# Wide score pieces on paired PSUM banks for the last four query tiles, two banks for transpositions, and a prologue whose maxima are taken over the partitions by TensorE

## The chip, the cores and the metric

The kernel runs on one core of a Trainium2 chip. The metric is the device time of one execution in microseconds. In what follows PE is TensorE, DVE is VectorE, ACT is ScalarE, POOL is GpSimd and SP is the engine that issues most DMAs.

## The reference, cut to what matters

`x` is (2, 2048, 512), the bias is (16, 2048, 2048), all in float32. One attention layer with 16 heads of 64, one shared key and value head, a null key and value, a causal mask and an additive bias:

```python
xn = layernorm(x, g_in)
q = (xn @ Wq) * 64 ** -0.5          # (2, 16, 2048, 64)
k, v = split(xn @ Wkv)              # (2, 2048, 64) each, with the null key and value ahead of them
sim = q @ k.T + bias                # (2, 16, 2048, 2049)
sim = where(causal_mask or not mask, -huge, sim)
out = softmax(sim) @ v
return x + layernorm(out @ Wo, g_out)
```

## The kernel before

**Tiles and rows.** The 2048 queries are 16 tiles t of 128. A tile has 32 rows, one for each head and batch (row = 32 t + 2 head + batch). Row work in tile t covers (t + 1) * 128 keys, so late tiles are the costly ones. All matrix products are float16 products in which an operand is split into a high part (taken by ACT) and a low part (the rest, taken by DVE, function `low`, L1054).

**The steps of a row.** PE makes scores in PSUM in *pieces* of up to 512 columns (`scores`, L808 and L810, two products a piece). DVE adds the bias to each piece, negates it and keeps the running minimum (`add_bias`, L1294); a row of tiles 12 to 15 has four pieces. The second and later adds of a row read the minimum of the one before and so wait for it. ACT takes the exponential of the whole row (L958). P is then transposed in *groups* of four blocks of 128 keys: PE transposes a group (`turn_p`, L820), ACT writes the high part (`p_high`, L908), DVE the low part (`p_low`, L1054), and PE multiplies with v (`times_v`, L844, L846, L848). From tile 8 on the first group of a row goes another way: POOL splits it (L652, L653) and a DMA transposes it. Tiles 12 to 15 thus have three groups a row on PE and one by DMA, and four *steps* a row, one for each group.

**Order.** Every engine runs a fixed order by steps. At step s PE does `turn_p(s + 3)`, the score pieces planned there (from tile 8 on those that DVE adds at step s + 1), `times_v(s)` and its part of the *side units*. ACT does `p_high(s + 3)`, then exponentials (in tiles 12 to 15 one a row, right behind the high part of the row's last group), then side units. DVE does its adds, then `p_low(s + 2)` (s + 3 in tiles 0 to 3). Side units (`other`) are the projections of the next tile and the output of the last one: x (transposition of the normalised rows), q, k, v, att, out. DVE takes the low part of the side units of step s - 1 behind the adds of step s.

**PSUM.** There are eight banks of 512 float32. One (`op`) gathers P times v. `sp` has two and `tp` five. From tile 8 on scores turn through three banks (`sp` 0 and 1, `tp` 4), groups through three (`tp` 0 to 2), and side units have `tp` 3. A group's bank comes free when its `p_low` is done, a piece's when its add is done.

**Prologue.** DVE sets the row of ones in `qb` (L1307), makes the mask row (L1150), takes the moments of x and the largest elements of the weights (L1073), scales `wkv32` by `g_in` (L1079), and normalises x. POOL multiplies Wq with the null key meanwhile (`null_product`, L664), then takes the largest values over the partitions with `partition_all_reduce` (`over_partitions`, L658). DVE makes scales of them (L1067 to L1107), POOL a square root (L673). Then ACT and DVE split the weights (L984, L1054), and the prologue units x, q0 to q7, k, v of tile 0 and x of tile 1 follow; the low part of Wv waits for a second `over_partitions` over the null products (`values_low`). A third one serves Wo in tile 0. SP starts the bias loads once Wq has been split and all null products are done, because Wq lies in the bias buffer.

## Time and profile before

| | |
|---|---|
| median of 3 runs | 1923.88 us (1919.78 to 1925.12) |
| profiled execution | 1922.64 us, span 1920.6 us |
| mean granted clock of TensorE | 0.985 |
| busy share PE, DVE, ACT, POOL | 89%, 86%, 73%, 46% |

The first exponential of a tile starts at 70.1 us (tile 0), 114.8, 170.0, 234.1, 306.1 (tile 4), 404.6, 510.3, 621.6, 746.1 (tile 8), 861.2, 982.8, 1113.9, 1253.6 (tile 12), 1405.2, 1565.7 and 1733.8 us (tile 15). These are the stretches used for the windows below. A busy share is an average over stages: the start is a chain of single waits, the end is a pipeline in which PE and DVE are both nearly full. PE's busy time is modelled with overlapping ends, so its pace is better read from the distance between the starts of its instructions.

### The profile page before, as it was taken

To read this page: it belongs to the slowest core of one execution; us is meant where nothing else is said; L and a number is where in the kernel's file an instruction comes from. 1 tells how busy PE (TensorE), PEld (TensorE's weight loads), DVE (VectorE), ACT (ScalarE), POOL (GpSimd) and SP (SyncE) were. 2 spreads that over 40 slices of the span, in tenths; PEclk is the share of its full clock that TensorE was granted. 3 is DMA by queue.
4 is the path that set the end of the run, shared out by engine and by line. 5 is a ranking of instruction groups with operands and counts; after the bars stand their busy time and mean duration, and the time that the engine had idled before them with its cause. 6 is when DMAs were issued, how large, how long until landed. Compare 5 with 4: busy or idle time off the path is not lost.

```text
span 1920.6 us, 60082 instructions
## 1 busy us (share of the span) xinstructions
PE 1718.5 (89%) x22928; PEld 1377.5 (72%) x22928; DVE 1650.0 (86%) x4346; ACT 1393.7 (73%) x2893; POOL 881.8 (46%) x1261
## 2 busy tenths in 40 slices
PE   1689998787988988898999999999999999999997
PEld 1577777676777776677777776776877777787775
DVE  7787787787887988888889899899999898999996
ACT  2486676666776766777777777788788787878784
POOL 2164343231321214767666575564455444446444
PEclk9799999999999999999999999999999999999999
DMA  3132233232232324977788768677567566666662
GB/s 127 35 88 80 77 96 95 62 99 70 88 102 64 111 67 102 192 157 185 169 175 187 161 159 189 152 170 177 147 163 173 140 158 155 164 155 149 179 160 68
DMA packets 324830, 251.96 MB, mean 131 GB/s; under 512 B 276225, under 2 KB 282881, under 8 KB 321538
## 3 DMA queue, kind: packets, MB, share of 16 engines
q1 hardware_dynamic: 322464, 239.39, 50.2%
q10 hardware_dynamic: 2082, 8.73, 2.2%
q8 instruction: 184, 3.01, 0.7%
q14 instruction: 100, 0.82, 0.1%
HBM read 164.18 MB, written 8.39 MB: 90 GB/s over the span
## 4 chain that ended last, share of the span: by engine, by line
PE 40%; DVE 13%; issue 5%; ACT 3%; DMA 2%; POOL 1%; DVEq 0%; POOLq 0%; ACTq 0%
PE tp L820 9%; PE tp L727 8%; DVE ps L1294 6%; PE sp L808 4%; PE sp L810 4%; PE op L844 4%; PE op L846 3%; PE op L848 3%; DVE ptl L1054 3%; PE tp L808 2%; PE tp L810 2%; DVE qa L1054 1%; DMA pt<-hl 1%; ACT ps L958 1%; ACT pth L908 1%
## 5 line engine op out<-in xcount | busy, mean ns | idle before, releaser
L908 ACT ACTIVATE pth<-tp 128x512 f16<-128x512 f32 (+3 forms) x1024 | 518.5, 514 | 258.1 <-PE tp L820 231.4
L1054 DVE SCALAR_TENSOR_TENSOR ptl<-tp,pth 128x512 f16<-128x512 f32 (+3 forms) x1024 | 598.0, 584 | 8.4 <-ACT pth L908 5.0
L820 PE MATMUL tp<-ident,ps 128*128 128x128 f32 x3328 | 549.2, 278 | 26.7 <-ACT ps L958 23.8
L958 ACT ACTIVATE ps<-ps,lifted 128x1152 f32<-128x1152 f32 (+7 forms) x256 | 417.6, 1631 | 8.3
L844 PE MATMUL op<-v,pth 128*128 128x64 f16 x3328 | 394.9, 194 | 29.6 <-DVE ptl L1054 29.0
L844 PEld LDWEIGHTS op<-v,pth 128*128 128x128 f16 x3328 | 308.6, 98 | 145.7 <-DVE ptl L1054 76.0
L820 PEld LDWEIGHTS tp<-ident,ps 128*128 128x128 f32 x3328 | 380.2, 142 | 45.1 <-issue 18.6
L1294 DVE CUSTOM_DVE_ANT_0 ps<-sp,bs,rowmin 128x512 f32<-128x512 f32 (+3 forms) x515 | 340.3, 661 | 81.4 <-PE sp L810 49.3
L1294 DVE CUSTOM_DVE_ANT_0 ps<-sp,bs,nsn 128x512 f32<-128x512 f32 (+3 forms) x470 | 323.5, 689 | 94.9 <-PE sp L810 66.5
L848 PE MATMUL op<-v,ptl 128*128 128x64 f16 x3328 | 392.1, 193 | 0.0
L846 PE MATMUL op<-v,pth 128*128 128x64 f16 x3328 | 391.5, 193 | 0.0
L808 PE MATMUL sp<-k,qa 128*128 128x512 f16 (+3 forms) x985 | 347.9, 353 | 27.1 <-DVE rowmin L1294 26.6
L652 POOL CAST hl<-ps 128x512 f16<-128x512 f32 x256 | 156.5, 611 | 463.7 <-ACT ps L958 463.2
L846 PEld LDWEIGHTS op<-v,pth 128*128 128x128 f16 x3328 | 302.1, 98 | 70.3 <-issue 1.0
L810 PE MATMUL sp<-k,qb 65*128 65x512 f16 (+3 forms) x985 | 349.8, 356 | 0.0
L653 POOL TENSOR_TENSOR hl<-ps,hl 128x512 f16<-128x512 f32 x256 | 297.5, 1162 | 21.1
L848 PEld LDWEIGHTS op<-v,ptl 128*128 128x128 f16 x3328 | 299.7, 98 | 0.0
L958 ACT ACTIVATE ps<-ps,rowmin 128x128 f32<-128x128 f32 (+7 forms) x256 | 197.2, 770 | 1.5 <-DVE rowmin L1294 1.5
L1294 DVE CUSTOM_DVE_ANT_0 ps<-tp,bs,rowmin 128x512 f32<-128x512 f32 (+3 forms) x253 | 155.3, 614 | 13.0 <-DVE rowmin L1294 5.8
L727 PE MATMUL tp<-xth,wqh 128*128 128x256 f16 x512 | 141.8, 277 | 20.2 <-DVE wql L1054 16.6
L727 PE MATMUL tp<-woh,ath 128*128 128x256 f16 (+1 forms) x488 | 137.0, 281 | 19.9 <-DVE atl L1054 19.9
L576 POOL TENSOR_SCALAR_AFFINE_SELECT bs<-bs 128x128 f32<-128x128 f32 x256 | 77.2, 305 | 159.6 <-DMA bs<-in_fside_16xSxS 158.8
(142 smaller groups left out, 3515.3 us busy)
## 6 DMA issues: line engine op xcount, KB each, us to landing
bs<-in_fside_16xSxS SPq DMA_DIRECT2D x16, 1024.0 KB, 5.3
bs<-in_fside_16xSxS SPq DMA_DIRECT2D x16, 960.0 KB, 5.1
bs<-in_fside_16xSxS SPq DMA_DIRECT2D x16, 896.0 KB, 4.7
bs<-in_fside_16xSxS SPq DMA_DIRECT2D x16, 832.0 KB, 5.7
bs<-in_fside_16xSxS SPq DMA_DIRECT2D x16, 768.0 KB, 4.9
bs<-in_fside_16xSxS SPq DMA_DIRECT2D x16, 704.0 KB, 4.7
bs<-in_fside_16xSxS SPq DMA_DIRECT2D x16, 640.0 KB, 4.6
bs<-in_fside_16xSxS SPq DMA_DIRECT2D x16, 576.0 KB, 4.6
```

What stands on the lines that cost most here:

```text
L653: nc.gpsimd.tensor_tensor(low, p, high, ALU.subtract).then_inc(split_ready, 1)
L727: ins = nc.tensor.matmul(dst, a, m, start=i == 0, stop=i == len(pairs) - 1, skip_group_check=True)
L808: nc.tensor.matmul(dst, qa[:, t % 2, h, b, :], k1[:, b, a:e], start=True, stop=False, skip_group_check=True)
L810: nc.tensor.matmul(dst, qb[0:DH + 1, t % 2, h, b, :], k2[0:DH + 1, b, a:e], start=False, stop=True, skip_group_check=True).then_inc(scores ...
L820: ins = nc.tensor.transpose(unit_bank(n)[:, i * P:(i + 1) * P], ps[:, row % ROWS, kb * P:(kb + 1) * P], ident[:, :])
L844: nc.tensor.matmul(dst, ph[:, a], v[:, kb, b, 0, :], start=at == 0 and i == 0, stop=False, skip_group_check=True)
L846: nc.tensor.matmul(dst, ph[:, a], v[:, kb, b, 1, :], start=False, stop=False, skip_group_check=True)
L848: ins = nc.tensor.matmul(dst, pl[:, a], v[:, kb, b, 0, :], start=False, stop=last and kb == keys(step)[-1], skip_group_check=True)
L908: return nc.scalar.activation(dst, src, ACT.Copy, scale=scale)
L958: nc.scalar.activation(ps[:, row % ROWS, 0:(t + 1) * P], ps[:, row % ROWS, 0:(t + 1) * P], ACT.Exp, bias=most, scale=-1.0, accum_out=rsum[ ...
L1054: return nc.vector.scalar_tensor_tensor(out=dst, in0=src, scalar=scale, in1=hi_half, op0=ALU.mult, op1=ALU.subtract)
L1294: nc.vector.tensor_tensor_reduce(ps[:, row % ROWS, a:e], piece_bank(q)[:, 0:e - a], bias_row(t, h, a, e), -1.0, least, ALU.add, ALU.min, r ...
```

## The change

1. **Pieces of up to 1024 columns from tile 12 on.** A row of tiles 12 to 15 has two pieces instead of four; one piece takes a pair of adjacent banks, PE fills it with two or four products per half as before and signals once, DVE adds it with one instruction.
2. **Banks.** All seven banks are one tensor `banks7`. From tile 12 on scores have the pairs 0-1 and 2-3, groups have banks 4 and 5, side units bank 6. The plan by steps for groups is unchanged. The two pieces of a row are made by PE at the first and third step of a row, and added by DVE at its second and fourth.
3. **Prologue.** The first two `over_partitions` are done by PE (transposition of the maxima), DVE (maximum along the row, then a diagonal) and PE (ones times the diagonal). ACT scales `wkv32` behind the evictions of the two x units. DVE normalises x between the second and third weight maximum. POOL sets the row of ones in `qb`, one half behind the null products and the other in tile 0. The null products are done only once Wq and Wk have been split. Moved with them are: the semaphore on which the bias loads wait (it comes with the last null product), the mask row's own semaphore, the x units of tile 1 (from the prologue to the first steps of tile 0), and the normalisation of x of tile 1.
4. **DVE's order in tiles 0 to 7.** The low part of a step's side units comes at the end of that step, ahead of the next step's adds, instead of behind them. From tile 8 on the order is as before.

```diff
@@ constants
-APART, SPARE = TP - 1, TP
+SIDE, SPARE = 6, 2
 WIDE_FROM = 8
+PAIR_FROM = 12
@@ plan
-            for a in range(0, width, CHUNK):
+            size = 2 * CHUNK if tile_of(row) >= PAIR_FROM else CHUNK
+            for a in range(0, width, size):
...
-        number |= {(1, "x", b): len(PROLOGUE) + b for b in range(B)}
...
+            if t == 0:
+                theirs = [(1, "x", b) for b in range(B)] + theirs
...
-        GROUPS = {0: [0, 1, 2, APART, SPARE], APART_FROM: [0, 1, 2, SPARE], WIDE_FROM: [0, 1, 2]}
-        SCORES = {0: [("sp", 0), ("sp", 1)], WIDE_FROM: [("sp", 0), ("sp", 1), ("tp", SPARE)]}
+        GROUPS = {0: [3, 4, 5, SIDE, SPARE], APART_FROM: [3, 4, 5, SPARE], WIDE_FROM: [3, 4, 5], PAIR_FROM: [4, 5]}
+        SCORES = {0: [0, 1], WIDE_FROM: [0, 1, 2], PAIR_FROM: [0, 2]}
@@ POOL
-            for c in range(C - 1):
-                null_product(c)
-            over_partitions(1, 0, 14)
             far = eng.to_reg(-FAR)
             eng.wait_ge(square_ready, 1)
             nc.gpsimd.tensor_tensor(sc[:, 2:3], sc[:, 1:2], powers[:, 0:1], ALU.pow).then_inc(root_ready, 1)
-            eng.wait_ge(root_ready, 1)
-            null_product(C - 1)
-            over_partitions(2, 14, 16)
+            eng.wait_ge(weights_ready, 3)
+            eng.wait_ge(nk_in, 16)
+            for c in range(C):
+                null_product(c)
+            eng.wait_ge(product_ready, C)
+            link(nc.gpsimd.memset(qb[DH:DH + 1, 0, :, :, :], MASK_ONE))
+            stand(eng, ones_ready)
             x_std(1)
...
+                    if t == 0 and r == 12:
+                        eng.wait_ge(bias_ready, heads_done)
+                        nc.gpsimd.memset(qb[DH:DH + 1, 1, :, :, :], MASK_ONE).then_inc(ones_ready, 1)
+                        eng.wait_ge(ones_ready, 2)
@@ PE
-                nc.tensor.matmul(dst, qa[:, t % 2, h, b, :], k1[:, b, a:e], start=True, stop=False,
...
+                for c in range(a, e, CHUNK):
+                    f = min(c + CHUNK, e)
+                    dst = piece_bank(q, c - a, f - a)
+                    nc.tensor.matmul(dst, qa[:, t % 2, h, b, :], k1[:, b, c:f], start=True, stop=False,
+                                     skip_group_check=True)
+                    ins = nc.tensor.matmul(dst, qb[0:DH + 1, t % 2, h, b, :], k2[0:DH + 1, b, c:f], start=False,
+                                           stop=True, skip_group_check=True)
+                ins.then_inc(scores_full, 1)
...
+            def over_partitions(n, a, e):
+                scratch = op[:, :, :].rearrange("p r d -> p (r d)")
+                eng.wait_ge(maxes_ready, n)
+                nc.tensor.transpose(scratch[0:e - a, 0:P], maxes[:, a:e], ident[:, :]).then_inc(turned_maxes, 1)
+                eng.wait_ge(diagonal_ready, n)
+                nc.tensor.matmul(scratch[:, a:e], ones[0:e - a, :], diagonal[0:e - a, 0:e - a], start=True, stop=True,
+                                 skip_group_check=True).then_inc(allmax_ready, 1)
@@ ACT
+            def wkv_scaled():
+                eng.wait_ge(small_in, 16 * 3)
+                eng.wait_ge(wkv_in, 16)
+                for c in range(C):
+                    nc.scalar.activation(wkv32[:, c, :], wkv32[:, c, :], ACT.Copy, scale=gcol[:, c:c + 1]
+                                         ).then_inc(wkv_ready, 1)
@@ DVE
-                for c in range(C):
-                    ins = nc.vector.tensor_scalar(wkv32[:, c, :], wkv32[:, c, :], gcol[:, c:c + 1], None, ALU.mult)
-                link(ins)
+                eng.wait_ge(wkv_ready, C)
...
+            def to_all(n, a, e):
+                scratch = op[:, :, :].rearrange("p r d -> p (r d)")
+                eng.wait_ge(turned_maxes, n)
+                link(nc.vector.tensor_reduce(largest_of[0:e - a, :], scratch[0:e - a, 0:P], AX_X, ALU.max,
+                                             apply_absolute_value=True))
+                nc.vector.tensor_scalar(diagonal[0:e - a, 0:e - a], ident[0:e - a, 0:e - a], largest_of[0:e - a, :],
+                                        None, ALU.mult).then_inc(diagonal_ready, 1)
+                eng.wait_ge(allmax_ready, n)
+                return scratch[:, a:e]
...
-            nc.vector.memset(qb[DH:DH + 1, :, :, :, :], MASK_ONE)
...
-                for e, lo, hi in beside.get(step - 1, []):
-                    if hi == COST[e[1]]:
-                        other(*e)
+                if step > WIDE_STEP:
+                    for e, lo, hi in beside[step - 1]:
+                        if hi == COST[e[1]]:
+                            other(*e)
...
+                if step < WIDE_STEP:
+                    for e, lo, hi in beside[step]:
+                        if hi == COST[e[1]]:
+                            other(*e)
```

## Rows read from the trace of the kernel before

**Rows 1.** Busy time of each engine over the whole span, from the page.
```profile
PE 1718.5 (89%) x22928; PEld 1377.5 (72%) x22928; DVE 1650.0 (86%) x4346; ACT 1393.7 (73%) x2893; POOL 881.8 (46%) x1261
```
**Rows 2.** Windows: stretch, its length, busy us (instructions) of PE, weight loads, DVE, ACT, POOL, clock, DMA.
```profile
0.00:70.00 70.00, 19.40 (x152) 16.37 (x152) 51.87 (x94) 16.96 (x35) 14.44 (x24) 0.92 0.29 96
...
405.00:510.00 105.00, 89.83 (x1132) 74.59 (x1133) 84.45 (x234) 70.49 (x164) 26.76 (x47) 0.98 0.27 84
...
1254.00:1405.00 151.00, 145.75 (x2041) 114.53 (x2040) 140.62 (x394) 118.85 (x227) 81.12 (x109) 0.99 0.68 163
...
1734.00:1891.00 157.00, 155.62 (x2223) 120.19 (x2222) 146.27 (x354) 128.50 (x205) 78.04 (x104) 1.00 0.62 154
```
**Rows 3.** Timeline of the prologue: start us, length us, engine, line, what [idle before].
```profile
2.76 6.88 DVE L1307 MEMSET qb<- 1x8192 f16 x1 [1.74 <-issue]
...
13.59 4.56 DVE L1073 TENSOR_REDUCE hl<-bs 128x1 f32<-128x1024 f32 x4
...
14.89 6.95 POOL L664 TENSOR_TENSOR att<-bs,ps 128x1024 f32<-128x1024 f32 x3
18.07 4.24 DVE L1079 TENSOR_SCALAR ps<-ps,gcol 128x128 f32<-128x128 f32 x4
...
27.71 0.45 POOL L658 PARTITION_ALL_REDUCE hl<-hl  x1 [5.87 <-issue]
28.19 0.16 DVE L1067 TENSOR_REDUCE sc<-hl 128x1 f32<-128x8 f32 x1 [3.86 <-POOL hl L658]
...
35.58 0.59 POOL L673 TENSOR_TENSOR sc<-sc,powers 128x1 f32<-128x1 f32 x1 [7.42 <-issue]
...
36.59 2.02 DVE L1107 TENSOR_SCALAR gq<-gcol,sc 128x4 f32<-128x4 f32 x1
...
38.65 5.01 ACT L984 ACTIVATE wqh<-bs,gq 128x512 f16<-128x512 f32 x8 [12.05 <-DVE gq L1107]
```
**Rows 4.** Timeline of DVE: end of the weight splitting, one q unit, v unit, first add.
```profile
45.03 0.87 DVE L1054 SCALAR_TENSOR_TENSOR wkl<-ps,sc,wkh 128x256 f16<-128x256 f32 x2
46.16 0.86 DVE L1054 SCALAR_TENSOR_TENSOR qa<-tp,qa 64x256 f16<-64x256 f32 x2 [0.26 <-ACT qa L908]
47.05 1.22 DVE L1124 TENSOR_REDUCE ps<-att 128x16 f32<-128x1024 f32 x1
...
61.25 0.14 DVE L1067 TENSOR_REDUCE sc<-hl 128x1 f32<-128x2 f32 x1
...
69.71 0.34 DVE L1294 CUSTOM_DVE_ANT_0 ps<-sp,bs,nsn 128x128 f32<-128x128 f32 x1
```
**Rows 5.** Waits between 405 and 510 us (tile 5), by the engine that waited.
```profile
DVE ps L1294 <- PE sp L810: 13.6, 21, 2.9
...
PE tp L779 <- DVE atl L1054: 3.1, 2, 1.7
```
**Rows 6.** Timeline of DVE in tile 12: two adds in a row, the last one short.
```profile
1310.03 0.75 DVE L1294 CUSTOM_DVE_ANT_0 ps<-sp,bs,rowmin 128x512 f32<-128x512 f32 x1 [0.22 <-DVE rowmin L1294]
1310.71 0.08 DVE L1294 DVE_READ_ACCUMULATOR2_ANT rowmin<- 128x1 f32 x1
1310.71 0.69 DVE L1054 SCALAR_TENSOR_TENSOR ptl<-tp,pth 128x512 f16<-128x512 f32 x1
1311.31 0.34 DVE L1294 CUSTOM_DVE_ANT_0 ps<-sp,bs,rowmin 128x128 f32<-128x128 f32 x1
```
**Rows 7.** Timeline of PE, same row: first group, its first score product, third group.
```profile
1308.04 0.60 PE L820 MATMUL tp<-ident,ps 128*128 128x128 f32 x4
1308.48 0.38 PE L808 MATMUL sp<-k,qa 128*128 128x512 f16 x1
...
1310.56 0.27 PE L820 MATMUL tp<-ident,ps 128*128 128x128 f32 x1
```
**Rows 8.** Timeline of ACT in tile 15: third group's high part, exponential, next first group.
```profile
1803.10 0.60 ACT L908 ACTIVATE pth<-tp 128x512 f16<-128x512 f32 x1 [0.95 <-PE tp L820]
...
1805.92 0.58 ACT L908 ACTIVATE pth<-tp 128x512 f16<-128x512 f32 x1
```

More of the change, by code:

```diff
@@ L378, in cond_attention, with take @@
         assert all(number[e] < apart_unit for e in number if e not in apart)
-        GROUPS = {0: [0, 1, 2, APART, SPARE], APART_FROM: [0, 1, 2, SPARE], WIDE_FROM: [0, 1, 2]}
-        SCORES = {0: [("sp", 0), ("sp", 1)], WIDE_FROM: [("sp", 0), ("sp", 1), ("tp", SPARE)]}
+        GROUPS = {0: [3, 4, 5, SIDE, SPARE], APART_FROM: [3, 4, 5, SPARE], WIDE_FROM: [3, 4, 5], PAIR_FROM: [4, 5]}
+        SCORES = {0: [0, 1], WIDE_FROM: [0, 1, 2], PAIR_FROM: [0, 2]}
         bank_of, had_by, holder = {}, {}, {}
         counts = {"unit": 0, "piece": 0}
-        def take(key, of, bank):
+        def take(key, of, bank, width=1):
             bank_of[key] = bank
-            had_by[key] = holder.get(bank)
-            holder[bank] = key
+            had_by[key] = [holder[k] for k in range(bank, bank + width) if k in holder]
+            for k in range(bank, bank + width):
+                holder[k] = key
             counts[of] += 1
@@ L401, in scores_at @@
             return here + (pieces_at[step + 1] if step + 1 < len(steps) else [])
+        PAIR_STEP = min(step for step in range(WIDE_STEP, len(steps))
+                        if any(tile_of(pieces[q][0]) >= PAIR_FROM for q in scores_at(step)))
         groups, banks = GROUPS[0], SCORES[0]
         for n in range(first_unit):
-            take(("unit", n), "unit", ("tp", groups[counts["unit"] % len(groups)]))
+            take(("unit", n), "unit", groups[counts["unit"] % len(groups)])
         for step in range(BEGIN, len(steps)):
@@ L413, in cond_attention, with piece_bank @@
             if step + AHEAD in pe_group:
[L414 removed]
+                take(("unit", unit_of["p", step + AHEAD]), "unit", groups[counts["unit"] % len(groups)])
             for q in scores_at(step):
[L416 removed]
+                take(("piece", q), "piece", banks[counts["piece"] % len(banks)],
+                     -(-(pieces[q][2] - pieces[q][1]) // CHUNK))
             for e, lo, hi in beside[step]:
                 if e not in apart:
[L419 to L423 removed]
+                    take(("unit", number[e]), "unit", groups[counts["unit"] % len(groups)])
+        before_apart = max(n for n in range(apart_unit) if bank_of["unit", n] == SIDE)
         def unit_bank(n):
[L427 to L431 removed]
+            return banks7[:, bank_of["unit", n], :]
+        def piece_bank(q, a, e):
+            at = bank_of["piece", q] * CHUNK
+            return banks7[:, :, :].rearrange("p k n -> p (k n)")[:, at + a:at + e]
         last_sp = bank_of["piece", len(pieces) - 2]
@@ L552, in _ @@
             eng.wait_ge(ident_ready, 1)
+            link(nc.gpsimd.memset(ones[0:MAXES, :], 1.0))
+            stand(eng, diagonal_ones)
             def inverse_std(a, eps):
@@ L1007, in _ @@
                 other(0, kind, i)
-            for b in range(B):
-                other(1, "x", b)
             next_row, taken = 0, 0
@@ L1310, in _ @@
             weight_maxes()
-            norm_x(0)
-            scales()
+            found = to_all(1, 0, 14)
+            scales(found)
             for kind, i in PROLOGUE:
@@ L1326, in _ @@
                     moments_x(1)
-            norm_x(1)
-            for b in range(B):
-                other(1, "x", b)
             next_low = 0
```

87 lines of the change are left out of this document (44 added, 43 removed).

## The prediction

> **What bounds the kernel now.** I read the page first. Over the span PE and DVE are the fullest engines [rows 1], but the share is a mean over stages, so the windows by tile come next. In the first 70 us PE works 19 us and DVE 52 us [rows 2]: this is a chain of single waits. In tile 12 PE is busy 145.75 of 151 us and DVE 140.62, in tile 15 PE 155.62 of 157 us and DVE 146.27 [rows 2]: both are nearly full, and PE a little fuller. In tile 5 neither is (89.83 and 84.45 of 105 us). So the change acts on three different things: a latency chain, a half-filled pipeline, and one in which two engines are full at once. For the chain I read the timeline of the prologue [rows 3, 4], for the pipeline single rows of tiles 12 and 15 [rows 6 to 8].
>
> **The prologue, part by part.** All times here are starts in the profiled execution.
>
> DVE's memset of `qb` (6.88 us) leaves DVE [rows 3]. The four weight maxima take 4.56 us and start at 13.59. They can start 6.9 us earlier at most, 0 at least if Wq isn't there. Wq is loaded ahead of the other weights, so I take 4.6, a start at 9.0. With the normalisation of x between them (about 1.0 us) they end near 14.6. The scaling of `wkv32`, 4.24 us on DVE, goes to ACT, which does it behind the x units, near 15 to 16. Four columns of work can't need the 2.02 us that `gq` took [rows 3], nor 128 columns 1.06 us each: both ran beside a null product on POOL. On ACT without that neighbour I put the four at 1 us. Four short operations (1.1 us together) then give the maxima near 17.1, where before it was 18.07 + 4.24 + 1.1 = 23.4.
>
> From there to DVE's first use of the maxima over all partitions it was 28.19 - 23.4 = 4.8 us. Now there are four short operations on PE and DVE in turn. The trace has no such pair; DVE's smallest operations take 0.14 to 0.16 us [rows 3, 4], and a hop between engines about as much again, so I take 1.4 us in all (bounds 0.9 and 4.8): 18.5. The scales take 1.2 us to the square, and POOL's square root came only at 35.58, after 7.42 us in which POOL waited for nothing that the profile shows, right behind its all-reduce [rows 3]. With no all-reduce ahead of it, the root ends near 20.3, and with 0.4 us of DVE and a `gq` of 0.2 us ACT starts to split Wq near 21.0 instead of 38.65. That is 17.6 us earlier.
>
> The splitting is as long as before, so Wk is done at 45.9 - 17.6 = 28.3. Only now POOL starts the null products, 6.95 / 3 = 2.32 us each, done at 30.6, 32.9, 35.3 and 37.6. DVE takes each between two q units. Before, a q unit and such a reduction took 0.86 + 1.22 us, 2.1 with the gaps [rows 4]; now the pace is 2.32, and the first is waited for about 1.2 us. So the stretch from the first q unit (46.16) to the value scales (61.25), 15.1 us, becomes 15.1 + 1.2 + 4 x 0.24 = 17.3, and starts at 28.5: 45.8. The second maximum over the partitions now lies in DVE's own chain, 0.9 us: 46.7. From the value scales to the first add it was 69.71 - 61.25 = 8.5 us, of which about 3.6 are tile 1's x units, which move into tile 0: 46.7 + 4.9 = 51.6. The first add comes 18.1 us earlier. The moved x units then cost tile 0 about 2 us. The prologue gives 16 us.
>
> What lies beside it: the bias loads wait for the last null product (37.6), still 14 us ahead of the first add. POOL's memset of 4096 columns costs between 3.4 us (half of DVE's 6.88) and 9.3 (at the null product's 2.27 ns a column); it ends at 41 to 47, and the first bias edges behind it take some 1 us more, so it is hidden. Its second half in tile 0 holds up POOL's bias edges, which have a lead of ten rows of 1.4 us (44.7 us over 32 rows); if that cover is gone it costs up to 3 us. The prologue's range is 10 to 18 us.
>
> Two rules fit these rows. The Trainium skill, page "SBUF — State Buffer", section "Who interferes with whom", says that DVE and GpSimd share one port pair under an exclusive lock, held for a whole instruction; by that rule `gq` shrinks fully and DVE's 4.24 us were mostly waiting, which the trace agrees with. The Trainium skill, page "GPSIMD Engine Reference", section "Instruction dispatch", gives about 6 us for the first call of newly loaded code, invisible in a profile; POOL's 5.87 and 7.42 us [rows 3] agree. Priced by that page's figure alone the root would come some 6 us earlier instead of the row's 7.42.
>
> **DVE's order in tiles 0 to 7.** In tile 5 PE waits 3.1 us for the low part of the att units, and DVE waits 13.6 us for scores in 21 places [rows 5]. A side unit's low part now comes ahead of one add (0.75 us) [rows 6], so its bank comes free up to that much earlier; the add comes later, but scores are made three rows ahead. At best each of the eight tiles saves its wait of about 1.5 to 3 us, at worst DVE waits for ACT in front of each of its adds beside a side unit. I take a gain of 6 us, range 12 gained to 6 lost.
>
> **Tiles 12 to 15 on DVE.** An add of 512 columns holds DVE for 0.68 us (1310.03 to 1310.71), and 384 columns more or less change it by 0.75 - 0.34 = 0.41 us, so 0.133 us of it are fixed [rows 6]. Of four adds a row two go, 0.27 us, and the gap of 0.22 us between adjacent adds goes where it is, because a group's low part now stands between the two adds. For 32 rows that is 8.5 us and some 4 more, about 13 us a tile, 50 in all. An upper bound for an instruction across two banks is the two old ones, which is no gain; the row's slope says 1.23 us and I take that.
>
> **Why this isn't 50 us.** PE does the same products as before, and has 5.25 us of idle time in tile 12 and 1.4 us in tile 15 [rows 2]: about 13 us over four tiles, perhaps twice that since modelled ends hide short waits. That is what a faster DVE can set free. Against it stands the third bank that groups lose. The third group of a row must now wait until the low part of the first is done. In the shown row the first group starts at 1308.04 and the third at 1310.56 [rows 7], while the first one's low part runs from 1310.71 to 1311.40 [rows 6]: here the third group would start 0.84 us later. Without queueing the way is 0.60 + 0.57 + 0.69 us and some 0.15 of hops, 2.0 us, inside the 2.5 us between the two groups, so the new wait shrinks as DVE has less in front of it. What it can't shrink is ACT: third group's high part to the next first group's is 2.82 us, with the exponential between them [rows 8]; with that high part (0.58), the low part (0.69), the third group's transposition (0.60) and 0.15 of hops a closed loop of 4.85 us arises. A row of tile 15 takes 157.2 / 32 = 4.91 us, one of tile 12 4.73, where the exponential is about 0.3 us shorter and the last group three blocks smaller: the loop is there near 4.1. So tile 15 gains nothing, tiles 12 to 14 a part of PE's idle time. I take 5 us gained for all four; bounds are 30 gained and 35 lost.
>
> **Sum.** 1922.6 (the profiled execution, 1.2 below the median) - 16 - 6 - 5 = 1895.6, at the median 1897 us.
>
> **The rivals.**
> 1. *Two group banks lose more than the pairs give, and the kernel gets slower.* For it: the 0.84 us of the shown row, and a loop with no slack in tile 15. Against it: DVE is then 13 us a tile emptier. Each 0.1 us on all 128 rows costs 12.8 us. Forecast without the late tiles is 22 us faster, so slower by over 0.3% needs 28 us, or 0.22 us a row. At 0.3 us a row it is 1901 + 38 = 1939. A milder form, 0.12 us a row, ends at 1916. The Trainium skill, page "Perfetto Trace Analysis", section "Matmuls", asks for groups to rotate through banks so that evictions overlap the next group; by that rule fewer banks cost, and the rows agree only in that the third group now runs into a low part.
> 2. *DVE was the true bound of the late tiles, and most of its relief comes through.* For it: PE's busy time is modelled, and DVE's gap-free stretches. Then 30 us more are won: 1897 - 25 = 1872. Against it: PE is 99% busy in tile 15.
> 3. *The prologue's head start is lost again*, by late null products, POOL's memset in tile 0 or x units in a tile that waits anyway. Then 8 of 16 us stay: 1905.
>
> **How the numbers follow.** Forecast 0.55, rival 1 with end slower 0.07 and milder 0.13, rival 2 0.13, rival 3 0.12. A measurement of this kernel can tell about 0.3%, 5.8 us, from no change. The forecast alone has 1887 to 1908. To leave out no more than 2 in 10 the range takes in most of rival 2 and the milder rival 1: 1874 to 1917. Faster 0.84, within 0.3% 0.09, slower 0.07.
>
> **What would show it.** ACT starts to split Wq near 21 us and the first add comes near 52. Tile 12's adds take 1.2 us, and DVE's busy time in a late tile falls by about 8 us. A wait of PE's third group for a low part appears, under 0.2 us a row. PE's waits for att units in tiles 4 to 7 shrink. The prediction is wrong if tiles 12 to 15 change by more than 15 us either way, if Wq's splitting starts after 26 us, or if tiles 0 to 7 get longer.

## The result and the profile after

The changed kernel takes 1931.7 us at the median (1929.4 to 1937.9, six runs) against 1922.9 (1919.8 to 1925.9, six runs): a ratio of 1.005, 95% interval 1.0032 to 1.0069. It is slower by 0.5%; the prediction had 1897. The profiled execution spans 1928.9 us, where the one before spanned 1920.6.

First the total by stages. I cut each span at the first exponential of each tile, as ACT ran it; every number of this table is a difference between such starts in one profiled execution.

```
us                        to first  tile   tiles   tiles   tiles   behind
                          exp.      0      1-7     8-11    12-15   last exp.
before                    70.1      44.7   631.2   507.6   637.5   29.5
after                     52.5      53.9   603.6   508.2   679.3   31.4
difference                -17.6     +9.2   -27.6   +0.6    +41.9   +1.9
prediction                -18.1     +2     -6      0       -5      0
```

Three terms were mis-sized by more than 5 us, one of them with the wrong sign. The page's first line and the windows show where the engines work (stretch, its length, busy us (instructions) of PE, weight loads, DVE, ACT and POOL, clock, DMA share, GB/s); they answer to [rows 1, 2], and tile 14 is added.

```profile
PE 1730.2 (90%) x22934; PEld 1390.5 (72%) x22934; DVE 1607.1 (83%) x3833; ACT 1393.8 (72%) x2897; POOL 885.2 (46%) x1262
```

```profile
0.00:52.00 52.00, 19.54 (x150) 15.73 (x150) 38.57 (x86) 16.99 (x37) 17.22 (x24) 0.90 0.38 128
387.00:487.00 100.00, 89.72 (x1148) 74.48 (x1145) 84.60 (x238) 71.58 (x166) 27.99 (x50) 1.00 0.29 88
1218.00:1381.00 163.00, 148.91 (x2058) 118.39 (x2055) 134.65 (x270) 122.15 (x229) 82.50 (x110) 0.98 0.63 152
1547.00:1734.00 187.00, 169.34 (x2289) 134.96 (x2288) 146.24 (x261) 131.91 (x228) 80.56 (x107) 0.96 0.61 140
1734.00:1898.00 164.00, 157.23 (x2236) 122.92 (x2234) 139.63 (x236) 126.97 (x206) 78.38 (x103) 1.00 0.60 147
```

DVE's work did fall in the late tiles, by 6.0 us in tile 12 and 6.6 in tile 15. PE has the same instructions as before, but 14 us of idle time in tile 12, where before it had 5.25, and 18 in tile 14; the window of tile 14 before reads:

```profile
1566.00:1734.00 168.00, 161.67 (x2289) 128.36 (x2288) 153.58 (x391) 132.24 (x228) 81.24 (x107) 1.00 0.65 156
```

Tile 14 also shows a second cost. Its 2289 PE instructions were busy for 161.67 us at a granted clock of 1.00 before, and for 169.34 us at 0.96 after. The windows of tiles 12 to 15 together put the two costs side by side, first before, then after:

```profile
1253.60:1891.10 637.50, 619.88 (x8729) 488.06 (x8726) 589.73 (x1533) 508.16 (x888) 323.29 (x426) 0.99 0.64 158
```

```profile
1218.10:1897.50 679.40, 629.00 (x8732) 499.80 (x8727) 561.22 (x1029) 507.65 (x888) 322.80 (x426) 0.98 0.62 148
```

PE is idle for 17.6 us before and 50.4 after, 33 us more, and busy for 9 us more. The two make up the 41.9 us. Nearly all of the idle time after is one wait, for a low part where a group is transposed:

```profile
PE banks L841 <- DVE ptl L1094: 47.5, 56, 2.2
```

**The prologue**, timeline of after, answering to [rows 3] (start us, length us, engine, line, what [idle before <- released by]):

```profile
7.91 1.22 DVE L1115 TENSOR_REDUCE hl<-bs 128x1 f32<-128x1024 f32 x1 [1.45 <-DMA bs<-in_L_cond_Wq]
...
19.20 0.55 POOL L685 TENSOR_TENSOR sc<-sc,powers 128x1 f32<-128x1 f32 x1 [11.59 <-DVE sc L1145]
20.44 0.23 DVE L1155 TENSOR_SCALAR gq<-gcol,sc 128x4 f32<-128x4 f32 x1
20.70 5.01 ACT L1025 ACTIVATE wqh<-bs,gq 128x512 f16<-128x512 f32 x8 [5.76 <-DVE gq L1155]
28.02 9.28 POOL L679 TENSOR_TENSOR att<-bs,ps 128x1024 f32<-128x1024 f32 x4 [8.28 <-DVE wkl L1094]
37.37 3.50 POOL L691 MEMSET qb<- 1x4096 f16 x1
```

ACT splits Wq from 20.70 (predicted 21.0), the null products run from 28.02 (28.3), and the memset takes 3.50.

**Tile 14's waits** in after and in before (who waited <- for whom: us in total, times, longest):

```profile
PE banks L841 <- DVE ptl L1094: 16.5, 14, 2.2
DVE qa L1094 <- ACT qa L942: 13.8, 8, 2.4
```

```profile
PE op L844 <- DVE ptl L1054: 4.9, 8, 1.0
...
DVE qa L1054 <- ACT qa L908: 3.7, 3, 1.2
```

PE now waits at L841, where a group is transposed, for a low part on DVE. The timeline of one such place:

```profile
1561.54 1.90 ACT L992 ACTIVATE ps<-ps,lifted 128x1920 f32<-128x1920 f32 x1
...
1563.43 0.75 ACT L942 ACTIVATE qa<-banks 64x256 f16<-64x256 f32 x2
...
1564.21 0.86 DVE L1094 SCALAR_TENSOR_TENSOR qa<-banks,qa 64x256 f16<-64x256 f32 x2 [2.28 <-ACT qa L942]
1565.10 0.56 DVE L1094 SCALAR_TENSOR_TENSOR ptl<-banks,pth 128x384 f16<-128x384 f32 x1
1565.58 1.28 DVE L1341 CUSTOM_DVE_ANT_0 ps<-banks,bs,nsn 128x1024 f32<-128x1024 f32 x1
...
1565.72 0.66 PE L841 MATMUL banks<-ident,ps 128*128 128x128 f32 x4 [2.21 <-DVE ptl L1094]
```

DVE has a q unit's low part at the head of its queue. Its high part stands on ACT behind the exponential. DVE waits 2.28 us for it, and the third group's low part, which could have run, waits behind it; it takes 0.56 us only at 1565.10. The bank it frees is one of two, so the next row's second group waits 2.21 us. With three banks it would not have needed this one. Right behind this wait the granted clock falls to its lower level, 1.2 GHz, from about 1566.9 to 1570.3 us (window of after, the clock is third from the end):

```profile
1566.00:1570.00 4.00, 4.00 (x38) 3.24 (x37) 3.62 (x7) 1.51 (x4) 0.00 (x0) 0.61 1.05 91
```

There are four such stretches of 3.4 us in tile 14 after, and none before. In tiles 12 to 15 the clock is at the lower level for 20.5 us after and 10.2 before. By an estimate from these stretches the 10 us more cost up to 5 of the 9 us by which PE is busier; the rest of the 9 isn't split, and that the wait causes the fall isn't tested by itself.

### The profile page after: what moved, and what is told of

Its sections match the earlier page's. It is cut to its first block, busy times and chain, and to the rows that moved or that the text cites. A ratio compares the mean times of both kernels' runs of the same rounds, so it can differ in the third digit from the quotient of the medians.

```text
span 1928.9 us, 59582 instructions
## 1 busy us (share of the span) xinstructions
PE 1730.2 (90%) x22934; PEld 1390.5 (72%) x22934; DVE 1607.1 (83%) x3833; ACT 1393.8 (72%) x2897; POOL 885.2 (46%) x1262
## 4 chain that ended last, share of the span: by engine, by line
PE 62%; DVE 15%; issue 9%; ACT 9%; DMA 3%; POOL 2%; DVEq 0%; POOLq 0%; SPq 0%; ACTq 0%
PE banks L745 16%; PE banks L841 15%; PE banks L828 8%; PE banks L830 8%; PE op L865 5%; DVE ptl L1094 5%; PE op L869 4%; PE op L867 4%; DVE ps L1341 4%; ACT ps L992 3%; ACT pth L942 2%; DVE qa L1094 2%; DMA pt<-hl 2%; DVE atl L1094 1%; ACT qa L942 1%
## 5 line engine op out<-in xcount | busy, mean ns | idle before, releaser
L942 ACT ACTIVATE pth<-banks 128x512 f16<-128x512 f32 (+3 forms) x1024 | 518.6, 513 | 305.3 <-PE banks L841 280.2
L841 PE MATMUL banks<-ident,ps 128*128 128x128 f32 x3328 | 553.0, 280 | 81.5 <-DVE ptl L1094 53.6
L1094 DVE SCALAR_TENSOR_TENSOR ptl<-banks,pth 128x512 f16<-128x512 f32 (+3 forms) x1024 | 588.3, 584 | 34.8 <-ACT pth L942 32.3
L1341 DVE CUSTOM_DVE_ANT_0 ps<-banks,bs,nsn 128x512 f32<-128x512 f32 (+4 forms) x512 | 423.0, 826 | 56.6 <-PE banks L830 30.3
L828 PE MATMUL banks<-k,qa 128*128 128x512 f16 (+3 forms) x1280 | 448.6, 351 | 21.4 <-DVE rowmin L1341 20.7
L841 PEld LDWEIGHTS banks<-ident,ps 128*128 128x128 f32 x3328 | 380.2, 142 | 110.9 <-DVE ptl L1094 85.1
L830 PE MATMUL banks<-k,qb 65*128 65x512 f16 (+3 forms) x1280 | 445.5, 352 | 0.0
L1341 DVE CUSTOM_DVE_ANT_0 ps<-banks,bs,rowmin 128x512 f32<-128x512 f32 (+7 forms) x512 | 373.2, 729 | 72.3 <-PE banks L830 53.1
L828 PEld LDWEIGHTS banks<-k,qa 128*128 128x128 f16 x1280 | 127.4, 100 | 67.5 <-DVE rowmin L1341 31.4
L830 PEld LDWEIGHTS banks<-k,qb 65*128 65x128 f16 x1280 | 126.5, 99 | 41.9 <-issue 0.8
L745 PE MATMUL banks<-woh,ath 128*128 128x256 f16 (+1 forms) x496 | 138.5, 279 | 15.7 <-DVE atl L1094 15.7
```

The costliest lines, as they stand in the source:

```text
L745: ins = nc.tensor.matmul(dst, a, m, start=i == 0, stop=i == len(pairs) - 1, skip_group_check=True)
L828: nc.tensor.matmul(dst, qa[:, t % 2, h, b, :], k1[:, b, c:f], start=True, stop=False, skip_group_check=True)
L830: ins = nc.tensor.matmul(dst, qb[0:DH + 1, t % 2, h, b, :], k2[0:DH + 1, b, c:f], start=False, stop=True, skip_group_check=True)
L841: ins = nc.tensor.transpose(unit_bank(n)[:, i * P:(i + 1) * P], ps[:, row % ROWS, kb * P:(kb + 1) * P], ident[:, :])
L942: return nc.scalar.activation(dst, src, ACT.Copy, scale=scale)
L1094: return nc.vector.scalar_tensor_tensor(out=dst, in0=src, scalar=scale, in1=hi_half, op0=ALU.mult, op1=ALU.subtract)
```

## The experiments

The kernel before was timed anew beside each set of kernels, with medians from 1920.8 to 1923.4 us. So a difference of 2 or 3 us between kernels of different sets isn't shown. Tile times are from one profiled execution each.

**Which part of the late tiles costs.** One kernel without the wide adds, and with the banks of before (in tiles 12 to 15):

```diff
-PAIR_FROM = 12
+PAIR_FROM = 16
```

> The changed kernel without its late part: pieces of up to 512 columns, three score banks and three group banks in tiles 12 to 15 as before; prologue and DVE's order in tiles 0 to 7 stay changed. Theory A (the two group banks cost the late tiles 42 us) and rival B (the wide pieces do) both expect tiles 12 to 15 back at 637 us, so about 1931.7 - 42 = 1890 us. If the late loss were carried over from the early tiles instead (rival C), it would stay above 1915.

Measured 1887.6 us, ratio 0.9822 (0.9797 to 0.9846). Tiles 12 to 15 take 635.4 us, as before (637.5). So everything else in the change is worth 33 to 35 us, and the late tiles' part costs 44.

The next keeps the two group banks, with narrow adds and four single score banks:

```diff
-            size = 2 * CHUNK if tile_of(row) >= PAIR_FROM else CHUNK
+            size = CHUNK
-        SCORES = {..., PAIR_FROM: [0, 2]}
+        SCORES = {..., PAIR_FROM: [0, 1, 2, 3]}
```

> The changed kernel with pieces of up to 512 columns everywhere, but groups keep two banks from tile 12 on and scores have the other four, one for each piece. Theory A (two group banks are the cost): tiles 12 to 15 stay at 670 us or more, because DVE has its four adds a row again besides: 1930 to 1955 us. Rival B (the wide pieces and their pairs are the cost): about 1890 us.

Measured 1973.0 us, ratio 1.0273 (1.0251 to 1.0295); tiles 12 to 15 take 721.7 us. Theory A's mechanism holds, but the price is above its range. This splits the term: the bank that groups lose to scores costs 1973.0 - 1887.6 = 85 us, and the wide adds, with the plan of steps that goes with them, give 41 of it back. Tiles 12 to 15 of the kernel with three banks, then of this one, and PE's greatest wait in this one:

```profile
1214.20:1849.70 635.50, 618.17 (x8730) 486.94 (x8727) 589.42 (x1533) 508.00 (x889) 323.47 (x426) 0.99 0.64 158
```

```profile
1215.50:1937.20 721.70, 640.21 (x8728) 501.04 (x8725) 601.18 (x1533) 511.20 (x888) 323.35 (x426) 0.98 0.56 139
PE banks L841 <- DVE ptl L1094: 79.7, 96, 2.8
```

Of the 86 us between the two stretches PE is idle for 64 and busy for 22. The clock is at its lower level for 34.1 us in the second and 6.8 in the first, which by the same estimate makes up to 14 of the 22. So the price of the bank is the wait and, behind it, a slower PE.

A single DVE order is changed in the third kernel, where in the paired steps a row's low part comes ahead of the side units instead of behind them:

```diff
-                if step > WIDE_STEP:
+                if WIDE_STEP < step < PAIR_STEP:
                     for e, lo, hi in beside[step - 1]:
...
                     next_low += 1
+                if step >= PAIR_STEP:
+                    for e, lo, hi in beside[step - 1]:
+                        if hi == COST[e[1]]:
+                            other(*e)
```

> The changed kernel, but from the paired tiles on DVE takes a group's low part ahead of the last step's side units instead of behind them. Theory A with its second half (a low part stands behind a side unit whose high part stands behind the exponential on ACT, up to 2.3 us in tile 14): 1905 to 1922 us. If side units in front of low parts don't matter, 1929 to 1935 us.

Measured 1909.1 us, ratio 0.9941 (0.9921 to 0.9961), 22.6 us below the changed kernel. Tiles 12 to 15 take 654.2 us. Tile 14's waits in this kernel:

```profile
DVE qa L1094 <- ACT qa L942: 8.0, 7, 1.9
PE banks L841 <- DVE ptl L1094: 7.8, 9, 1.7
```

PE's wait of 16.5 us is 7.8, and over tiles 12 to 15 the 47.5 us are 26.7. So the order shown at the place above is the larger part of the loss: 25 of the 42 us. What makes up the other 17 us is not shown. This kernel is 0.6% faster than the kernel before the change, but still slower than the one without wide adds. The fourth kernel was to take the exponential out of the ring, two steps earlier in ACT's order, behind the first group's high part (`4: 6` becomes `4: 8` in its table).

> The changed kernel with the exponential of tiles 12 to 15 two steps earlier: behind the high part of a row's first group instead of its third. Theory A says that with two banks a ring closes each row: third group's high part, exponential, next first group's high part, its low part, third group's transposition. Without the 2.3 us of the exponential in it, the third group's wait for a low part mostly goes: 1895 to 1915 us. Rival B: no change, 1932 us.

A clear miss: 1986.9 us, ratio 1.0346 (1.0321 to 1.0371), tiles 12 to 15 at 734.4 us. The exponential now stands between the first and the second high part (timeline of this kernel in tile 14):

```profile
1733.88 0.60 PE L841 MATMUL banks<-ident,ps 128*128 128x128 f32 x4
...
1734.32 1.90 ACT L992 ACTIVATE ps<-ps,lifted 128x1920 f32<-128x1920 f32 x1
...
1735.67 0.49 PE L841 MATMUL banks<-ident,ps 128*128 128x128 f32 x3
...
1736.22 0.96 ACT L942 ACTIVATE pth<-banks 128x512 f16<-128x512 f32 x2
```

The second group is transposed by 1734.48, and ACT comes to its high part only at 1736.22, behind the exponential; by then the third group lies in the other bank, and both are shut. The lower clock takes 68 us of these tiles here, against 20.5 in the changed kernel. An exponential of 1.9 us costs less in its old place, ahead of the first group's high part, than between two high parts of a row. The run doesn't tell what the exponential costs in its old place.

**The other bank, the order, tile 0.** If two banks are too few for groups, they can have three, and the wide adds one pair instead of two:

```diff
-        GROUPS = {..., PAIR_FROM: [4, 5]}
-        SCORES = {..., PAIR_FROM: [0, 2]}
+        GROUPS = {..., PAIR_FROM: [3, 4, 5]}
+        SCORES = {..., PAIR_FROM: [0]}
```

> Wide adds in tiles 12 to 15 as in the changed kernel, but the banks shared out the other way: three for groups, one pair for scores instead of two. All else as in the changed kernel (1931.7 us; with no wide adds 1887.6). Theory A, it is the third group bank that is missing: PE's waits of a group for a low part fall from 84 us over four tiles to under 45. But the next pair of scores can only start when the add before it has ended, and PE, in order, waits for it in L828 or L830; from the undisturbed row (an add of 1.27 us, eight products of 0.43 us for two pieces, 4.86 us a row) this wait is 0.1 to 0.7 us a row, 13 to 90 us in all: 1890 to 1950 us, with the waits at L828 or L830 and not at L841. Rival B, the wide adds themselves delay the low parts: the waits at L841 stay above 70 us and the kernel takes over 1950 us.

Measured 1970.4 us, ratio 1.026 (1.0239 to 1.0281), over the 1950 of theory A; tiles 12 to 15 take 718.1 us. Tile 14's waits:

```profile
PE banks L828 <- DVE rowmin L1341: 26.6, 22, 3.1
DVE ps L1341 <- PE banks L830: 23.9, 36, 2.0
```

The place is as expected: over tiles 12 to 15 PE waits 74.6 us at L828 for an add, within the 13 to 90 us expected, and at L841 no longer. (The expectation has 84 us for the waits at L841 in the changed kernel; the view of PE's waits gives the 47.5 us above.) The kernel's time is outside theory A all the same, and rival B's sign, waits at L841 above 70 us, is absent too. With one pair, the products and the add that reads them take turns, and both PE and DVE wait. Neither of these two ways of sharing out seven banks does as well as no pairs; others, such as a pair in the last tile alone, weren't tried.

The order of tiles 0 to 7 is set back in the next kernel, on top of the one without wide adds:

```diff
-                if step > WIDE_STEP:
+                if step > BEGIN:
                     for e, lo, hi in beside[step - 1]:
...
-                if step < WIDE_STEP:
-                    for e, lo, hi in beside[step]:
-                        if hi == COST[e[1]]:
-                            other(*e)
```

> No wide adds and no bank given to them (three group banks, three score banks in all tiles from 8 on), and DVE's order of before: a side unit's low part behind the row's adds in tiles 0 to 7. Prologue and everything else as in the changed kernel. The kernel with no wide adds and the new order ran in 1887.6 us, its tiles 1 to 7 together 27 us shorter than those of the kernel before. Theory A: that gain is the order's, so tiles 1 to 7 get some 20 to 27 us longer again and the kernel takes 1907 to 1915 us. Rival B: the gain comes from elsewhere (the x units that moved into tile 0, other banks for the units), the order gives only the 6 us of the prediction: 1892 to 1895 us. Rival C: the order gives nothing: 1888 us.

Measured 1915.3 us, ratio 0.9968 (0.9954 to 0.9981): 27.7 us more than with the new order, and tiles 1 to 7 take 631.9 us, as before (631.2). Theory A holds. PE's waits in tile 5, first of this kernel, then of the changed one:

```profile
PE banks L797 <- DVE atl L1094: 3.1, 2, 1.7
PE banks L745 <- DVE atl L1094: 2.6, 2, 1.4
PE op L865 <- DVE ptl L1094: 1.7, 3, 0.7
PE banks L764 <- DVE xtl L1094: 1.5, 1, 1.5
PE banks L745 <- DVE qa L1094: 1.0, 1, 1.0
```

```profile
PE banks L797 <- DVE atl L1094: 1.8, 2, 1.4
PE banks L745 <- DVE atl L1094: 1.1, 2, 0.7
PE op L865 <- DVE ptl L1094: 0.8, 4, 0.2
PE banks L764 <- DVE xtl L1094: 0.6, 1, 0.6
PE banks L745 <- DVE qa L1094: 0.3, 1, 0.3
```

The five sum to 9.9 and 4.6 us, 5.3 of the 5.8 us between the two kernels' tile 5. The same order shortens all five. The third is a wait for a row's own low part, which no longer stands behind the side units. By tiles the gain lies in tiles 4 to 7 (6.9, 5.8, 5.6 and 6.5 us); tiles 1 to 3 together give 3.5.

Two edits of tile 0 alone, on the kernel without wide adds: the second memset directly behind the first one, and SP's load of x for tile 2 two heads later.

```diff
-                    if h == 3 and t < QT - 2:
+                    if h == (5 if t == 0 else 3) and t < QT - 2:
...
             stand(eng, ones_ready)
+            nc.gpsimd.memset(qb[DH:DH + 1, 1, :, :, :], MASK_ONE).then_inc(ones_ready, 1)
+            eng.wait_ge(ones_ready, 2)
             x_std(1)
...
-                    if t == 0 and r == 12:
-                        ...
```

> No wide adds, three group banks; besides, in tile 0 only: SP issues the load of x for tile 2 two heads later (behind the bias loads of heads 4 and 5), and POOL's second memset of 4096 columns stands right behind the first in the prologue instead of behind row 12. The kernel with no wide adds and neither of the two ran in 1887.6 us; its tile 0 took 53.2 us, where before it took 44.7. Theory A: the wait for bias edges (3.5 us) and those behind the memset (3.8 and 4.5 us in one chain) made up most of tile 0's extra 8.5 us: tile 0 takes 45 to 48 us, the kernel 1879 to 1883. Rival B: tile 0 is longer for PE's added work of the x units at a lower clock: tile 0 stays above 50 us, the kernel at 1885 to 1888. Rival C: the second memset now delays the first bias edges in the prologue: the first exponential comes later than 52.5 us by up to 3.5 us.

Measured 1883.6 us, ratio 0.9812 (0.979 to 0.9834). Tile 0 takes 50.1 us, at the edge of B, and the kernel's time is just above A's range. C's sign is absent: the first exponential comes at 52.8 us. To these edits the next kernel adds the low parts ahead of the side units from tile 8 on:

> As the kernel without wide adds and with both tile 0 edits; besides, from tile 8 on DVE does a row's low part ahead of the side units of the step before, instead of behind them. With the wide adds and two group banks that order was worth 22 us. Theory A: it was worth this only because the ring of two banks had no catch-up; with three banks a late low part is made up for by the next groups, so the order changes tiles 8 to 15 by less than 6 us either way: 1875 to 1887 us, no more than 6 us from its neighbour. Rival B: the side units in front of the low part cost with three banks too: 10 to 20 us faster than its neighbour, 1862 to 1870 us. Rival C: the side units' banks come free later, which costs PE: 5 to 15 us slower.

Measured 1876.5 us, ratio 0.9772 (0.9752 to 0.9792), 7.1 below its neighbour: a little outside A, well short of B. Its tiles 8 to 11 are 6.8 us shorter, tiles 12 to 15 1.3 longer. In tiles 12 to 15 the same order gave 25 us with two banks; with three it gives nothing there.

**How much slack two banks leave.** Two small activations ahead of each exponential, in tiles 12 to 15:

```diff
+                    if t >= 12:
+                        for k in range(2):
+                            nc.scalar.activation(pad[:, k:k + 1], rowmin[:, r // BODY % 2, r % BODY, 3:4],
+                                                 ACT.Identity, bias=lift)
                     nc.scalar.activation(most, rowmin[:, r // BODY % 2, r % BODY, 3:4], ACT.Identity, bias=lift
```

> The changed kernel (wide adds, two group banks), and in tiles 12 to 15 two more activations of one column ahead of each row's exponential, into a scratch column that nothing reads. Each takes 0.29 us in the trace, so ACT's way from a row's third high part to the next row's first one grows by 0.4 to 0.6 us. ACT has over 30 us of idle time in such a tile. Theory A, a ring of two banks with no slack, through ACT: all of it shows, 0.4 to 0.6 us on up to 128 rows, 1970 to 2005 us. Rival B, the loss of the late tiles comes from DVE's or PE's order and ACT has slack: under 10 us more, 1930 to 1942 us.

> The same two added activations in the kernel without wide adds and with three group banks (1887.6 us without them). Theory A: with three banks a high part may be 0.5 us late without PE waiting, since the following rows catch up: 3 to 20 us more, 1890 to 1908 us, a third or less of what the same activations cost with two banks. Rival B: it costs as much as with two banks (40 to 75 us): then ACT itself is the bound, not the number of banks.

With two banks 1952.4 us, ratio 1.0168 (1.0143 to 1.0192), 20.7 more than without them; with three 1893.1 us, ratio 0.9863 (0.9841 to 0.9885), 5.5 more. Timeline of ACT with them:

```profile
1864.01 0.60 ACT L943 ACTIVATE pth<-banks 128x512 f16<-128x512 f32 x1 [1.32 <-PE banks L842]
1864.50 0.47 ACT L992 ACTIVATE pad<-rowmin,powers 128x1 f32<-128x1 f32 x2
1864.87 0.28 ACT L993 ACTIVATE lifted<-rowmin,powers 128x1 f32<-128x1 f32 x1
1865.18 2.00 ACT L996 ACTIVATE ps<-ps,lifted 128x2048 f32<-128x2048 f32 x1
```

They overlap, so they add 0.37 us to the path (1864.50 to 1864.87), 47 us over 128 rows, less than I had put on them. Two banks pass on 44% of it and three 12%. Theory A for three banks holds (3 to 20 us more). Both theories for two banks fail in part: the ring isn't closed in every row, as A would have it, nor has ACT slack, as B would. By tile two banks pass on 0.9, 5.1, 4.8 and 7.7 of the 11.8 us added to each. In tile 12, where the exponential is shortest, there is slack for nearly all of it; in tile 15 two thirds come through.

**The rest of tile 0.** SP's edit alone, on the kernel without wide adds:

> No wide adds, and of the two tile 0 edits only that of SP's queue (x of tile 2 loaded behind the bias of heads 4 and 5). Tile 0 took 53.2 us with neither edit and 50.1 with both. Theory A: the queue is the greater part, since the first bias edges were waited for 3.5 us with DVE idle: tile 0 takes 50 to 51.5 us here. Rival B: the memset is (two waits of 3.8 and 4.5 us behind it in the chain of the null probabilities): 52 to 53 us. The whole time is 1883 to 1888 us either way, and tells nothing.

Tile 0 takes 53.1 us (53.2 without the edit), in a kernel of 1886.0 us, ratio 0.9817 (0.9795 to 0.9839). The queue gives nothing that can be told from the spread (eight kernels with the same tile 0 as the changed one have 53.0 to 54.3 us), so the 3 us of the two edits together are the memset's. What the edit does is small: in the changed kernel POOL's edges of the next four heads start at 62.90 us, and with the edit the first one comes at 55.99, the next ones no sooner than 62.66. The next kernel mixes the two orders by tile (low part first in 9, 10, 11 and 14), with both tile 0 edits:

> No wide adds, both tile 0 edits, and the low part ahead of the side units in tiles 9, 10, 11 and 14 alone, where the last such kernel's tiles were 0.9, 3.6, 3.3 and 3.1 us shorter than its neighbour's; in tiles 8, 12, 13 and 15, where they were 1.2, 1.4, 2.6 and 0.3 us longer, the order stays. If tiles are independent: 1876.5 less 5.5 us, 1869 to 1874 us. Rival: what is won in a tile is only lead handed on to the next, and the mix gives no more than the order in all tiles: 1875 to 1880 us.

Measured 1873.7 us, ratio 0.9751 (0.9729 to 0.9772). Tiles 8 to 15 take 1133.7 us against 1139.1 in the profiled executions, 5.5 us less, as expected if tiles are independent. The medians differ by 2.8 us, less than the two intervals can tell apart, so the rival isn't excluded. And the last open term, the x units of tile 1 back in the prologue (PE's part of the edit):

```diff
-                theirs = [(1, "x", b) for b in range(B)] + theirs
...
             for kind, i in PROLOGUE:
                 other(0, kind, i, 0, COST[kind])
+            for b in range(B):
+                other(1, "x", b, 0, COST["x"])
```

> The last mix (no wide adds, both tile 0 edits, the low part ahead of the side units in tiles 9, 10, 11 and 14: 1873.7 us), with the two x units of tile 1 and their normalisation back in the prologue, where the kernel before had them. In the mix the first add came near 52.2 us and tile 0 took 49.0; in the kernel before tile 0 took 44.7. Theory A: the rest of tile 0's extra time is these units: tile 0 falls to 44 to 46 us, the first add comes 3.5 to 4.5 us later, and the whole stays within 3 us. Rival B: they cost what the prediction put on them, 2 us: tile 0 takes 46.5 to 47.5, the kernel is 1 to 3 us slower. Rival C: tile 0 stays at 49: then it is PE's lower clock or what POOL has behind it.

Measured 1872.9 us, ratio 0.9745 (0.9731 to 0.9758). Tile 0 takes 44.9 us instead of 49.0, and the first exponential comes at 56.2 instead of 52.6. Theory A holds: the units cost tile 0 4.1 us and the prologue 3.6, and the whole is the same within its noise wherever they stand. In these kernels tile 0 is accounted for: 53.9 to 44.9 us with the memset and the x units moved, where before it took 44.7.

## Why the prediction was wrong

**Tiles 12 to 15: forecast -5, bounds -30 and +35, measured +42.** The step that failed is the price of the third group bank: "inside the 2.5 us between the two groups, so the new wait shrinks as DVE has less in front of it", with ACT's loop as the only thing left ("What it can't shrink is ACT"). That made the bank nearly free; it measured 85 us. I built the ring from a plain row, found a loop of 4.85 us beside a row of 4.91, and took the average row for every row.

Three things were left out. A row with a side unit is not a plain row: ACT has the unit's high part behind the exponential, DVE waits for it, and the group's low part stands behind that wait. DVE's order as it stands ahead of the prediction puts the side units' low parts in front of the row's own, and this was not carried into the ring; turning it round gave 22.6 us. Then, with three banks the rows behind catch up most of a late low part, with two far less: 0.37 us more on ACT's way comes through to 12% with three and to 44% with two, and the order of the low parts gives nothing in tiles 12 to 15 with three and 25 us with two. And PE's waits come with stretches at the lower clock, 20.5 us instead of 10.2, for which no term stood in the sum. DVE had less work in front of the low parts, nearly as forecast (busy 28.5 us less over the four tiles, 7.1 a tile, forecast 8), but in the place shown its queue, not its work, made them late.

The prediction had 50 us less on DVE from the wide adds, of which some 13 us, perhaps twice that, could come through, because PE has no more idle time to give. Beside two banks 41 us came through (1973.0 to 1931.7), because PE is idle there for 81.5 us. So "Why this isn't 50 us" doesn't hold once a bank is taken away: the two effects don't simply add, and what wide adds would give beside three group banks and two pairs can't be read from these runs. The 0.84 us of the one row shown was a better measure than the loop without queueing: 85 us are 0.67 us a row, and 0.84 on every row would be 108. That one row comes near the mean is luck, not a method.

So rival 1 is what happened. It asked for 0.22 us a row for a slower kernel; the net is 41.9 / 128 = 0.33. PE's wait for a low part is 47.5 / 128 = 0.37 us a row, where the prediction had put it under 0.2. That the kernel ended at 1932 and not the rival's 1939 or above is the order's gain in tiles 0 to 7, less what tile 0 lost. The rule cited there, the Trainium skill, page "Perfetto Trace Analysis", section "Matmuls", asks for groups that rotate through banks; the runs now bear it out with 85 us for the third bank. I had read it as nearly neutral here.

**DVE's order in tiles 0 to 7: forecast -6, bounds -12 and +6, measured -27.7** (kernel against kernel; -27.6 in the table). The sign held. The size came from one row, PE's 3.1 us at the att units [rows 5], of which a part was to be saved in each tile. The same view has four further waits of PE for low parts that the edit also moves ahead, and the five give 5.3 us in tile 5. Seen at the same row alone the gain is 1.3 us. What an edit of an order is worth is the sum over all waits whose releaser it moves.

**The prologue: forecast 18.1 us to the first add, measured 17.6.** Most steps came close to their forecast: `gq` in 0.23 us (0.2), ACT at 20.70 (21.0), products at 28.02 (28.3). The agreement is in part two errors that cancel: the weight maxima ended at 16.1 us (17.1), and the way over PE and DVE from there took 1.8 us (1.4). By the Trainium skill, page "SBUF — State Buffer", section "Who interferes with whom", `gq` had to shrink fully once POOL was quiet, and it did. The root starts 0.3 us after DVE's scale before it (18.91 to 19.20), and no longer after 7.42 us without a reason that the profile shows [rows 3].

**What tile 0 gives back: forecast 2, measured 9.2.** "The moved x units then cost tile 0 about 2 us" is 4.1; the prologue gave up 3.6 us for them, so they are paid for in full in tile 0. "It costs up to 3 us" for the second memset is 3.1 (53.2 to 50.1, with an edit of SP's queue that alone gave 0.1). POOL is held 3.50 us at 87.89, and the next null probabilities on ACT wait for it:

```profile
87.89 3.50 POOL L712 MEMSET qb<- 1x4096 f16 x1
...
91.61 0.21 POOL L605 TENSOR_TENSOR pn<-rowmin,nsn 128x8 f32<-128x8 f32 x1 [0.22 <-POOL qb L712]
...
91.85 0.21 ACT L980 ACTIVATE pn<-pn 128x8 f32<-128x8 f32 x1 [3.82 <-POOL pn L605]
93.14 1.28 DVE L1094 SCALAR_TENSOR_TENSOR wol<-ps,sc,woh 128x1024 f16<-128x1024 f32 x1 [4.53 <-ACT woh L942]
```

I had looked at the bias edges alone as what stands behind it on POOL, with a lead of ten rows; the null shifts have none. The last 2 us of the 9.2 are not much more than what tile 0 differs by between executions of the same code (53.0 to 54.3 us in eight kernels, 49.0 to 50.2 in three with the memset moved); I can't split them further.

So of the head start of 17.6 us, 8.5 reached the end of tile 0 (106.3 us against 114.8), as in rival 3, which had 8. The sum of the measured terms is -17.6 + 9.2 - 27.6 + 0.6 + 41.9 + 1.9 = +8.4, the difference of the spans (8.3) but for rounding. The time came out 35 us above the forecast and not 56 because the order's gain, mis-sized the other way, stood against the late tiles' loss.

## What to carry to other kernels

A buffer taken from a rotation is not priced by the plain step: take the step in which something else stands in the releasing engine's queue, and ask whether the steps behind it can catch up. Here PE, the engine that waits, was busy 97% of the time in tiles 12 to 15 before the change, and with two banks they could not. Price a change of order by every wait whose releaser it moves, and a moved instruction by everything behind it on its new queue, not by the one you think of first. A head start won in a latency chain is lost again as far as the work taken out of it goes into the next stretch of single waits. The fastest kernels here (1873 to 1874 us, 2.5% below the kernel before) keep the quiet prologue and the new order, leave the adds narrow and the groups three banks, make both memsets in the prologue, and let a row's low part go first only in tiles 9 to 11 and 14.

## What the runs showed of the hardware

One addition across two banks of PSUM works and takes 1.28 us for 1024 columns, where two of 512 take 0.75 us each. It holds DVE for 1.20 us (from 1565.58 until the reading of its minimum starts at 1566.78), where two of 512 hold it for 0.68 us each [rows 6]; the estimate of 1.23 from the slope was near.

POOL's unexplained gap goes with its all-reduce, on both sides of it, and not with the first use of an operation alone. The changed kernel has one all-reduce left, in tile 0:

```profile
76.25 0.39 POOL L675 PARTITION_ALL_REDUCE hl<-hl  x1 [5.80 <-issue]
76.52 0.63 POOL L593 TENSOR_SCALAR_AFFINE_SELECT bs<-bs 128x128 f32<-128x128 f32 x2
83.88 0.19 POOL L621 TENSOR_TENSOR den<-pn,rsum 128x8 f32<-128x8 f32 x1 [6.72 <-issue]
```

The two selections right behind it start at once; the gap stands ahead of the first other operation. Ahead of the tensor operations of the prologue, with no all-reduce before them, there is no such gap: the ones at 19.20 and 28.02 us are released by DVE. What POOL does in the gap is not shown. The Trainium skill, page "GPSIMD Engine Reference", section "Instruction dispatch", has about 6 us for newly loaded code; the row behind the all-reduce shows 6.72 for a kind of operation that had already run.
